# Value products ahead of the transposes in five attentions, and the inverse row sums spread and applied at another point of the step

### What does this kernel compute?

```python
att = jnp.einsum('bhqd,bhkd->bhqk', q, k) * scale   # one is multiplied by a decay, one has a relative bias
att = jnp.where(mask, att, -inf)                    # three of the five are causal
att = jax.nn.softmax(att, axis=-1)
y = jnp.einsum('bhqk,bhkd->bhqd', att, v)
```

### What does the change do?

On TensorE the value products of a step now come ahead of its transposes, and the spread of the inverse sums comes behind them, one step later than before (in the last step it stays in front of the value products). It is a transpose now instead of a product with the identity. ScalarE copies a group's sums out of bank 7 in the middle of the step in which they are finished, not at the start of the next one. VectorE multiplies the inverse in at the start of the step after the spread, and for the last group at the end of the last step.

```diff
+            def sums_at(self, n):
+                return (n - 6) // NI if n >= 6 and (n - 6) % NI == 0 else None
             def inverse_at(self, n):
-                return (n - 6) // NI if n >= 6 and (n - 6) % NI == 0 else None
+                if n == self.quads + 2:
+                    return self.groups - 1
+                return (n - 7) // NI if 7 <= n < self.quads and (n - 7) % NI == 0 else None
...
+            def spread(g, s):
+                nc.tensor.wait_ge(inverse_wide, g + 1)
+                slot_read(at, s - at.RING)
+                for i in range(NI):
+                    last = nc.tensor.transpose(ring_bank(s)[:, i * P:(i + 1) * P], at.wide[:, i], ident)
+                last.then_inc(pt_ready, 1)
...
             # TensorE, step n: scores of quad n, then
-                if 1 <= n <= at.quads:
-                    (transposes of quad n - 1)
-                if n == at.quads:
-                    (first part of the output projection)
-                g = at.inverse_at(n)
-                if g is not None:
-                    (the spread, as matmul with ident)
+                if n == at.steps - 1:
+                    spread(at.inverse_at(n), s)
                     s += 1
                 if at.values_at(n) is not None:
                     (value products, unchanged)
+                if 1 <= n <= at.quads:
+                    (transposes of quad n - 1, unchanged)
+                if n < at.quads and at.inverse_at(n) is not None:
+                    spread(at.inverse_at(n), s)
+                    s += 1
+                if n == at.quads:
+                    (first part of the output projection, unchanged)
...
             # VectorE
-            for n in range(at.steps + 1):
-                if n >= 1 and at.inverse_at(n - 1) is not None:
+            for n in range(at.steps):
+                if 1 <= n <= at.quads and at.inverse_at(n - 1) is not None:
                     normalise(at.inverse_at(n - 1))
...
+                if n == at.steps - 1:
+                    normalise(at.inverse_at(n))
...
             # ScalarE
-                if n >= 1 and at.inverse_at(n - 1) is not None:
-                    g = at.inverse_at(n - 1)
-                    nc.scalar.wait_ge(pv_done, 2 * g + 2)
-                    nc.scalar.activation(at.on[:, g], bank(7), ACT.Copy).then_inc(sums_taken, 1)
                 for e in range(4):
+                    if e == 2 and at.sums_at(n) is not None:
+                        g = at.sums_at(n)
+                        nc.scalar.wait_ge(pv_done, 2 * g + 2)
+                        nc.scalar.activation(at.on[:, g], bank(7), ACT.Copy).then_inc(sums_taken, 1)
```

More of the change, by code:

```diff
@@ L776, in quads_tensor @@
                     last.then_inc(scores_ready, 1)
-                if 1 <= n <= at.quads:
[L778 to L786, removed]
-                if n == at.quads:
-                    nc.tensor.wait_ge(max_ready, 4 * at.quads)
-                    for i in range(NI):
-                        out_part(i, False)
-                g = at.inverse_at(n)
-                if g is not None:
[L793 to L798, removed]
+                if n == at.steps - 1:
+                    spread(at.inverse_at(n), s)
                     s += 1
@@ L819, in quads_tensor @@
                         last.then_inc(pv_done, 1)
+                if 1 <= n <= at.quads:
+                    for e in range(4):
+                        nc.tensor.wait_ge(exp_ready, 4 * (n - 1) + e + 1)
+                        if s >= at.RING:
+                            slot_read(at, s - at.RING)
+                        for kb in range(at.keys(n - 1) // P):
+                            last = nc.tensor.transpose(ring_bank(s)[:, kb * P:(kb + 1) * P],
+                                                       at.t[:, (n - 1) % 2, e, kb * P:(kb + 1) * P], ident)
+                        last.then_inc(pt_ready, 1)
+                        s += 1
+                if n < at.quads and at.inverse_at(n) is not None:
+                    spread(at.inverse_at(n), s)
+                    s += 1
+                if n == at.quads:
+                    nc.tensor.wait_ge(max_ready, 4 * at.quads)
+                    for i in range(NI):
+                        out_part(i, False)
             if ahead:
```

### What did one profiled run look like?

One profiled execution on the slowest core, in us unless ns is written; L12 is line 12 of the kernel. 1 busy time (PEld: TensorE's weight loads), 2 busy tenths in 40 slices (PEclk: granted clock), 3 DMA queues, 4 the chain that ended last, 5 costly groups with the idle time before them and its releaser, 6 DMA issues.

```text
span 8280.4 us, 107971 instructions
## 1 busy us (share of the span) xinstructions
PE 6966.4 (84%) x37528; PEld 4156.2 (50%) x37536; DVE 4898.6 (59%) x11072; ACT 4106.1 (50%) x9454; POOL 1505.0 (18%) x884
## 2 busy tenths in 40 slices
PE   7888888888887878888888888888888887888888
PEld 4544554554554545555454555545555554454445
DVE  5555555565566777877777777754554444444454
ACT  4444444443455666765767676633343333333443
POOL 0000000000003333634335363300000000000000
PEclk9999999999998889989988898889999998989899
DMA  1000000000001010100001010010000005445554
GB/s 59 4 3 6 4 3 6 4 4 6 4 4 55 25 32 28 36 27 28 25 28 36 27 32 28 25 50 9 6 6 8 7 6 141 108 125 141 132 134 113
DMA packets 214114, 315.07 MB, mean 38 GB/s; under 512 B 10112, under 2 KB 143360, under 8 KB 211712
## 3 DMA queue, kind: packets, MB, share of 16 engines
q1 hardware_dynamic: 213520, 307.19, 13.1%
HBM read 205.17 MB, written 102.50 MB: 37 GB/s over the span
## 4 chain that ended last, share of the span: by engine, by line
PE 69%; DVE 14%; ACT 9%; issue 6%; DMA 1%; DVEq 0%; SPq 0%; another core or an unknown queue 0%; ACTq 0%
PE psum L607 13%; PE psum L1380 11%; PE psum L1044 7%; PE psum L774 6%; PE psum L1366 5%; PE psum L783 5%; PE psum L815 4%; PE psum L1057 4%; PE psum L1882 4%; ACT arena L911 3%; DVE arena L866 3%; PE psum L761 2%; ACT arena L898 2%; PE psum L796 2%; PE psum L1785 1%
## 5 line engine op out<-in xcount | busy, mean ns | idle before, releaser
L911 ACT ACTIVATE arena<-arena 128x512 f32<-128x512 f32 (+3 forms) x2304 | 1390.4, 607 | 165.2 <-DVE arena L863 95.8
L1464 POOL TENSOR_TENSOR arena<-arena 128x1024 f32<-128x1024 f32 x512 | 1222.9, 2391 | 1139.3 <-DVE arena L1520 1133.1
L1520 DVE TENSOR_TENSOR_SCAN arena<-arena,psum 128x512 f32<-128x512 f32 x960 | 1163.8, 1218 | 81.6 <-PE psum L1366 13.3
L783 PE MATMUL psum<-const,arena 128*128 128x128 f32 x6912 | 1037.3, 289 | 102.7 <-ACT arena L898 73.9
L783 PEld LDWEIGHTS psum<-const,arena 128*128 128x128 f32 x6912 | 777.4, 146 | 564.3 <-ACT arena L911 309.0
L1380 PE MATMUL psum<-arena,const 128*128 128x512 f32 x2048 | 1048.4, 604 | 0.0
L1366 PEld LDWEIGHTS psum<-const,arena 128*128 128x128 f32 x3840 | 507.0, 148 | 600.9 <-issue 545.2
L774 PE MATMUL psum<-arena 32*128 32x512 f32 (+6 forms) x4608 | 638.0, 555 | 177.4 <-DVE arena L866 105.5
L866 DVE CUSTOM_DVE_ANT_0 arena<-psum,edge 128x512 f32<-128x512 f32 (+3 forms) x1280 | 602.4, 527 | 231.6 <-PE psum L774 231.1
L607 PE MATMUL psum<-arena 128*128 128x512 f32 (+6 forms) x1552 | 652.2, 568 | 89.9 <-SPq L341 34.8
L1366 PE MATMUL psum<-const,arena 128*128 128x128 f32 x3840 | 606.0, 286 | 109.8 <-ACT arena L1437 109.8
(11 more groups left out here) (195 smaller groups left out, 8834.3 us busy)
## 6 DMA issues: line engine op xcount, KB each, us to landing
arena<-bc_mid SPq DMA_DIRECT2D x272, 256.0 KB, 3.3
rel_mid<-arena SPq DMA_DIRECT2D x32, 1026.0 KB, 12.4
arena<-rel_mid SPq DMA_DIRECT2D x32, 1024.0 KB, 5.5
rel_mid<-arena SPq DMA_DIRECT2D x32, 770.0 KB, 8.7
arena<-rel_mid SPq DMA_DIRECT2D x32, 768.0 KB, 5.0
rel_mid<-arena SPq DMA_DIRECT2D x32, 514.0 KB, 8.4
arena<-rel_mid SPq DMA_DIRECT2D x32, 512.0 KB, 3.9
x_sb<-x_mid SPq DMA_DIRECT2D x27, 512.0 KB, 3.8
```

The lines of the kernel that those rows point to most:

```text
L783: last = nc.tensor.transpose(ring_bank(s)[:, kb * P:(kb + 1) * P], at.t[:, (n - 1) % 2, e, kb * P:(kb + 1) * P], ident)
L911: nc.scalar.activation(strip, strip, ACT.Exp, scale=1.0 if at.mode == "decay" else -1.0, bias=at.nmx[:, 4 * (n % 2) + e:4 * (n % 2) + e + ...
L1464: nc.gpsimd.tensor_tensor(sc.hc[:, k % 4], sc.hs[:, k % 3], sc.c_all[:, k // 2 % 4].rearrange("p (o s) -> p o s", o=1).to_broadcast([P, NH ...
L1520: nc.vector.tensor_tensor_scan(sc.hs[:, k % 3, e], sc.da[:, q % 6], addend, 0.0, ALU.mult, ALU.add).then_inc(scan_done, 1)
```

### How fast was the old version?

| | |
|---|---|
| time, median of 3 runs | 8279.7 us (8278.05 to 8285.55) |
| profiled execution: time, span | 8282.18 us, 8280.4 us |
| TensorE busy (matmul) | 6966.4 us, 84% of the span |
| VectorE busy | 4898.6 us, 59% |
| ScalarE busy | 4106.1 us, 50% |
| the chain that ended last | TensorE 69%, VectorE 14%, ScalarE 9%, issue 6% |
| transposes L783, matmuls | 1037.3 us in 6912; 102.7 us idle before them |
| value products L815 | 484.9 us in 7680 |
| spread L796 | 1152 matmuls of 275 ns (median) |
| exponentials L911 | 1390.4 us in 2304 |

### What was expected?

The prediction took TensorE's idle time, 2.2 us per full group and 1.6 per causal one, as the bound; 81 us inside the attentions plus 23 at the tail, about 104 off 8279.7, gave 8176 us, range 8080 to 8262.

### Did it help?

New time over old: 0.9875, so faster.

The changed kernel took 8178.79 us (median of 4, 8175.0 to 8180.05) against 8280.3 us before: ratio 0.9875, 95% interval 0.9861 to 0.989, 101.5 us less. The time came out of the attentions.

| us per attention, mean of 8 | before | after | forecast of the difference | measured |
|---|---|---|---|---|
| first block, first (decay, all keys) | 94.42 | 87.63 | -5.1 | -6.8 |
| first block, second (causal) | 77.41 | 73.88 | -1.85 | -3.5 |
| second block (8 heads, all keys) | 46.44 | 47.58 | -2.3 | +1.1 |
| third block (causal) | 71.25 | 69.22 | -1.85 | -2.0 |
| fourth block (causal, relative bias) | 72.11 | 70.23 | -1.85 | -1.9 |

A forecast was written before the change was run, and what follows sets the result against it.

The forecast's parts named there:

- the tail: Behind the last scores, products move into the exponentials wait: 0.93 us in 16 full attentions, 0.35 in 24 causal; 23 us.
- the mechanism forecast for it: Inside attentions: sums copied a step earlier, so VectorE multiplies while TensorE makes the next scores; part of 81 us.
- the change moves two things and removes nothing: In the attentions: the spread and the value products only change place, no work goes; TensorE's idle time bounds the gain.
- The step that took the new order for a gain: TensorE's list: value products fill its wait for exponentials and no longer delay the next scores; part of 81 us.
- The counter-case: Causal groups: products wait for copies, transposes held back, ScalarE idle; 72 times 1.0 us against 60 gained, 8310 us; slower 0.09.
- 1.4 us per full group: Gain per full group with an inner spread, 24 in the first attention and 8 in the second block: 45 us.
- 0.5 per causal group: Gain in us for each of 72 causal groups, smaller because ScalarE is nearly full there: 36 us.

### Why the time was forecast well and only some of its reasons held

The prediction added 104 us up from two things. Inside the attentions it took 81 us, for VectorE's multiplication by the inverse sums, which would no longer wait, and for value products ahead of the transposes, which would fill TensorE's waits; at the tail, behind an attention's last scores, it took 23 us for the order. With these two alone, the spread of the inverse sums (four blocks written into a bank of the ring) left a product, the kernel took 8246.01 us: 36.6 us less than before, with the attentions 52.3 us shorter, half of the 104.8 us by which the whole change shortened them. The other half came from a third thing, the shorter spread, which the prediction put at nothing. That its sum was right is luck.

**The main cause is the moved multiplication, and the mechanism forecast for it was right.** VectorE's next maxima stood behind a multiplication that waited for ScalarE's sums copy, which waited for value products at the end of TensorE's step. The profile before has VectorE idle 464.9 us in 136 waits there, 194.5 us of it in 104 inside the attentions; after, 241.7 us in 32 are left, all at the ends of attentions, and inside them VectorE waits 33.6 us for the spread instead. With this part alone, the value products still behind the transposes and the spread still a product, the kernel took 8156.24 us: 126 us gained, more than the whole change. Not all of that need be VectorE's wait: in that kernel the value products also stand between the transposes and the spread, and TensorE's wait there for a ring bank, 64.0 us in 104 spreads before, is gone. With the value products ahead of the transposes that wait stays, 51.0 us without the moved multiplication and 58.4 with it, and the move gains 58.4 us (8304.39 to 8246.01; 71.6 in the attentions). So its worth hangs on the order, and in the new order it is about that of the shorter spread.

**The step "the change moves two things and removes nothing" failed.** The spread went from a product with the identity to a transpose, and fell from 1.13 us in eight records to 0.63 in four. With only that undone, the changed kernel took 8246.01 us: 67 us of the 101.5 (52.5 by the attentions' own spans). 144 spreads at 0.50 us can give 72. The line stood in the diff; the forecast went on pricing the spread at 1.13, and it bounded the gain by TensorE's idle time in a group (2.2 and 1.6 us), as if its busy time could not shrink; that fell by 0.55 and 0.47 us. The Trainium skill, in "Perfetto Trace Analysis", section "Transposes", says that logical transposes should use the transpose and not a standard matmul, since it skips arithmetic; the trace agrees that the transpose is the shorter, with 0.63 against 1.13 us, and no run here shows what it skips.

**The step that took the new order for a gain failed.** It argued that value products ahead of the transposes fill TensorE's wait for exponentials and shorten the way to the next scores. In the first attention they do: with the order alone it took 91.15 us instead of 94.42, and with the order taken back from the changed kernel 88.96 instead of 87.63. Elsewhere other waits then stand open. Between the last transpose and the spread they can cover the time in which ScalarE empties a ring bank. In the kernel before they did not stand there, and the wait was 64.0 us; the moved multiplication, which puts the spread at the end of the step, would have brought them there, and the new order took them away again: TensorE waits there 58.4 us in 104 spreads, and 39.5 us for the sums copy ahead of the products. In the other steps they hold back the transposes, the more so where they wait themselves for VectorE's copies of a wide strip (0.20 us in a causal group, 7.2 in all): ScalarE's copies out of the ring wait 289.5 us for transposes and VectorE's 97.7, against 153.4 and 18.8 with the order put back. The order alone made the kernel slower, 8304.39 us. With transposes, value products and spread in this order again, and all else as changed, it took 8096.22 us, and neither its value products nor its spread waited for another engine. So the new order costs 83 us (87.3 in the attentions, an estimated 70 of it where only attentions of equal granted clock are compared). The two kinds of step were told apart: with that order in the spread's steps alone it took 8143.14 us, and 35.4 of 87.3 us of attention time came back. That the remaining 52 us are these late transposes is read from the traces; no run undid them by themselves.

**The counter-case was the better reading of the order.** The prediction's strongest way to the other side had the products wait for VectorE's copies, the transposes held back and ScalarE idle, 1.0 us in each of 72 causal groups, and 8310 us for the whole change. Late transposes and an idle ScalarE (0.98 us in a causal group) are what the trace shows, though the wait for the copies itself is small, and with the order taken back the 24 causal attentions got shorter by 3.0 to 3.4 us each, 77 us in all. It did not decide the outcome because the two gains together were larger. That the order alone gave 8304.39 us, near 8310, is chance: the 8310 had 60 us of other gains taken off.

**The terms came out by cancellation.** 1.4 us per full group in the first attention measured 1.46, and 0.5 per causal group in the fourth block 0.51, though about 0.5 us of each is the shorter spread. With the spread left a product the first attention was still 4.4 us shorter, of 5.1 forecast, but the third and the fourth block's only 0.35 and 0.14, of 1.85. The tail, sized at 23 us, is worth 4.1 (8 by the estimate at equal clock): with its step alone put back the attentions took 2792.3 us instead of 2788.2. The second block was forecast 2.3 us shorter per attention and became 1.1 longer (47.58 for 46.44). On its chain in the kernel before, TensorE worked without a pause through the middle steps; in the changed kernel's tail the value products hold up the transposes that VectorE needs for its last copies. With that step put back its attention took 46.63 us, and with the whole order put back 45.01. About half of the 0.95 us between 47.58 and 46.63 goes with the clock: at the same mean granted clock, 0.96, one such attention took 47.10 us in the changed kernel and 46.62 with the step put back.

### What carries over to other kernels?

Work that stands between two dependent instructions may be covering a wait that no profile line shows, because nothing idles there; before choosing its place to fill one gap, ask what the instruction behind it would wait for without it. Read each line of a diff for its form, not only for its place: one call changed from a product to a transpose was worth half of the net gain or more (52.5 of 104.8 us in the attentions, 67 of 101.5 by the medians). When a change has several parts, a sum that comes out right says little about them; undo them one at a time, and expect the worth of one to hang on the others (126 us for the moved multiplication in one order, 58 in the other).

### What did the runs show of the hardware?

An fp32 product of a 128x128 block with the identity left two weight loads (192 ns) and two products (275 ns) in the trace, its transpose one of each (141 and 273 ns); four blocks took 1.13 and 0.63 us on the chain. Also unexpected: the same code outside the attentions took 5366 to 5405 us in eight kernels that differ only in the attentions, at a granted clock from 0.899 to 0.889 there, and with one step of the tail put back 5366.0 us at 0.899 against 5389.0 at 0.893. So kernels that differ in one stage differed by some 20 us in others, where the granted clock differed too. Like attentions of one kernel took 72.51 us at a granted clock of 1.00 and 73.97 at 0.95.
